# Where a transformer kernel splits the next group's input tiles: before or after the attention output stage

## The chip, the cores and the metric

The kernel runs on all 8 NeuronCores of one Trainium2 chip, every core with the same program on its own two sequences of the batch, with no exchange between cores. The metric is the device time in microseconds of the slowest core. TensorE (PE) does the matmuls, VectorE (DVE) and ScalarE (ACT) the elementwise work, GpSimd (POOL) mostly issues stores and a few loads, SyncE (SP) issues most loads.

## The reference

One post-norm transformer layer on x of shape (16, 2048, 1024), float32:

```python
def attn(x):                        # 16 heads of 64, no token-by-token scores
    q, k, v = (proj(W, b) for ...)  # x @ W.T + b
    q = exp(q - max(q, axis=-1)); k = exp(k - max(k, axis=-1))
    kv = einsum('bhsd,bhse->bhde', k, v); k_sum = sum(k, axis=seq)
    denom = einsum('bhqd,bhd->bhq', q, k_sum) + 1e-06
    y = einsum('bhqd,bhde->bhqe', q, kv) / denom[..., None]
    return y @ Wo.T + bo
def ffn(x):                         # weights quantized to -1, 0, 1
    h = relu(x @ quantize(W1).T + b1)     # 1024 -> 4096
    return h @ quantize(W2).T + b2        # 4096 -> 1024
x = layernorm(x + attn(x))
x = layernorm(x + ffn(x))
```

## The kernel before

Float32 operands of the projections are split into a bfloat16 high part and a bfloat16 rest, and each projection is the sum of three products (high by high, high by rest, rest by high). A tile is 128 tokens by 1024 features.

**Phase 1** (the first 800 us or so) makes K and V tile by tile, sums `kv` and `k_sum` for both sequences, and quantizes the FFN weights. The change doesn't touch it.

**Phase 2** runs over 16 groups (`groups`: 2 sequences by 8), each of `TG = 2` tiles, called tile 0 and tile 1 here. It is software-pipelined by one group: while group n is in its attention part, the FFN that runs in between is that of group n-1. The loop body for group n emits, in this order:

1. `emit_qproj` (L668): for each of the two tiles `proj3` (L276) issues 48 matmuls of 128x512 on `xgh`, `xgl` (the split input) and `wq_h`, `wq_l`; DVE evacuates into `qb` (L676, L680).
2. `emit_x1tr(..., tis=(1,))` (L727): the transposes of tile 1 of the previous group's normalised `x1` (PE L742), evacuated by ACT (L750) and DVE (L756).
3. `emit_ffn` (L962) of the previous group, with the softmax-like work on q (`emit_qchain_tile`) and the second layernorm of the group before that injected between its 32 chunks. It ends with DVE adding the residual (L1040, L1045).
4. `load_x_tile` (L254) twice, for the two tiles of group n+1: a DMA from SyncE into `xg` (L258), then on ACT the high part `xgh` (L262), then on DVE the rest `xgl` (L266).
5. `emit_attn_rest` (L809) of group n. First for each tile: transposes of `qs` (PE L825), evacuation to `qsT` (ACT L835), product with `kv` (PE L853), evacuation to `yTh` (ACT L864) and `yTl` (DVE L869). Then for each tile: 48 matmuls of the output projection (PE L890 to L911, the last at L907), and the first layernorm: DVE bias and residual (L917, L922, L926), DVE and ACT alternating on the statistics (L772 to L798), and at the end ACT normalising `x1` (L802).
6. `load_xt` (L659) twice (SyncE, L662): the residual input of group n+1.
7. `emit_x1tr(..., tis=(0,))`: the same transposes and evacuations as in 2, for tile 0 of group n.

Then the next turn begins with `emit_qproj` of group n+1. What the program emits for one engine is that engine's order of work: each engine takes its list from the top (`Sched.replay`), and a semaphore wait holds up all that is behind it on that engine. `emit_qproj` for tile 0 waits for the DVE event of `xgl` (`xg_state["split"]`), the later half of the split.

There are four `xgh`/`xgl` buffers and two `xg` buffers. The `xg` DMA waits only for the split that last read its buffer.

Of the kernel before, what the change touches and what calls it, by code (L numbers as in the profile page):

```python
# [60 lines left out]
def build_program(p2_groups=NG):  # L61
# [104 lines left out]
    def dma_in(sem, fn, waits=()):  # L166
        sch.op("sync", fn, waits=waits, inc=sem, inc_n=16)
        sem.n += 16
        return (sem, sem.n)
# [9 lines left out]
    def ev(eng, sem, fn, waits=()):  # L179
        es = ENG_SEM.get(eng)  # L180
        if es is not None:
            assert sem is es, f"{eng} ops must inc their engine sem"
            sw = (es, es.n)
            sch.op(eng, fn, waits=waits, inc=sem, inc_n=1, self_wait=sw)
        else:
            sch.op(eng, fn, waits=waits, inc=sem, inc_n=1)
        sem.n += 1
        return sem.n

    def silent(eng, fn, waits=()):  # L190
        es = ENG_SEM.get(eng)
        if es is not None:
            sw = (es, es.n)
            sch.op(eng, fn, waits=waits, inc=es, inc_n=1, self_wait=sw)
            es.n += 1
        else:
            sch.op(eng, fn, waits=waits)
# [461 lines left out]
    def load_xt(si, gi, ti):  # L659
        tb = ti % 2  # L660
        st2["xt_dma"][tb] = dma_in(sXT[tb], lambda e, si=si, gi=gi, ti=ti,
                                   tb=tb: e.dma_start(  # L662
            out=xt[tb][:], in_=xtm[si, gi * TG + ti, :, :]),
            waits=((sV, st2["xt_free"][tb]),))
# [3 lines left out]
    def emit_qproj(si, gi):  # L668
        for ti in range(TG):
            bp = (gi * TG + ti) % 4  # L670
            pa, pb_ = qpb[ti]
            e_qp = proj3(bp, wq_h, wq_l, pa, pb_,
                         ((sV, max(xg_state["split"][bp],
                                   st2["r1_evac"][ti])),),
                         set_tfree=True)
            silent("vector", lambda e, ti=ti, pa=pa: e.scalar_tensor_tensor(  # L676
                qb[ti][:, 0:512], pa[:, 0:512], 1.0, bq_r[:, 0:512],
                op0=OP.mult, op1=OP.add), waits=((sT, e_qp), e_bias_q))
            st2["qb_evac"][ti] = ev("vector", sV, lambda e, ti=ti, pb_=pb_:
                                    e.scalar_tensor_tensor(  # L680
                qb[ti][:, 512:1024], pb_[:, 0:512], 1.0, bq_r[:, 512:1024],
                op0=OP.mult, op1=OP.add))
    def emit_qchain_tile(si, gi, c):
        if c in (2, 3, 4):
            ti, step = 0, c - 2
        elif c in (10, 11, 12):
            ti, step = 1, c - 10
        else:
            return
        if step == 0:  # L690
            ev("vector", sV, lambda e, ti=ti: e.tensor_reduce(
                nm[ti][:].rearrange("p (h o) -> p h o", o=1),
                qb[ti][:].rearrange("p (h d) -> p h d", d=HD),
                axis=AX.X, op=OP.max, negate=True),
                waits=((sV, st2["qb_evac"][ti]),))
            e_sub = ev("vector", sV, lambda e, ti=ti: e.tensor_tensor(
                qs[ti][:].rearrange("p (h d) -> p h d", d=HD),
                qb[ti][:].rearrange("p (h d) -> p h d", d=HD),
                nm[ti][:].rearrange("p (h o) -> p h o", o=1).broadcast_to(
                    [128, H, HD]), op=OP.add),  # L700
                waits=((sT, st2["qs_free"][ti]), (sS, st2["qs_sfree"][ti])))
            e_exp = ev("scalar", sS, lambda e, ti=ti: e.activation(
                qs[ti][:], qs[ti][:], AF.Exp), waits=((sV, e_sub),))
            st2["qs_sfree"][ti] = e_exp
            st2["qc_exp"][ti] = e_exp
        elif step == 1:
            silent("vector", lambda e, ti=ti: e.tensor_tensor(
                dt[ti][:], qs[ti][:], ksrep[:], op=OP.mult),
                waits=((sS, st2["qc_exp"][ti]), st2["ksrep_dma"]))
            silent("vector", lambda e, ti=ti: e.tensor_reduce(  # L710
                den[ti][:].rearrange("p (h o) -> p h o", o=1),
                dt[ti][:].rearrange("p (h d) -> p h d", d=HD),
                axis=AX.X, op=OP.add))
        else:
            silent("vector", lambda e, ti=ti: e.tensor_scalar(
                den[ti][:], den[ti][:], EPS_DEN, None, op0=OP.add))
            silent("vector", lambda e, ti=ti: e.reciprocal(
                den[ti][:], den[ti][:]))
            e_qsc = ev("vector", sV, lambda e, ti=ti: e.tensor_tensor(
                qs[ti][:].rearrange("p (h d) -> p h d", d=HD),  # L720
                qs[ti][:].rearrange("p (h d) -> p h d", d=HD),
                den[ti][:].rearrange("p (h o) -> p h o", o=1).broadcast_to(
                    [128, H, HD]), op=OP.mult))
            st2["ksrep_free"] = e_qsc
            st2["qsc"][ti] = e_qsc
# [357 lines left out]
    def mk_ln2_injector(psi, pgi, e_r2_pair):  # L1083
        state = {}

        def inj(c):
            if c == 6:
                emit_ln_red(ot2, 0, 16, e_r2_pair[0])
                emit_ln_red(ot2, 1, 16, e_r2_pair[1])
                state["s1"] = emit_ln_seg1b(LN2_SQ, 16, st2["lnt2_free"])  # L1090
            elif c == 7:
                e_d = 0
                for ti in range(TG):
                    e_d = emit_ln_seg2(ot2, ti, LN2_SQ, 16, qs[1][:],
                                       state["s1"],
                                       ((sT, st2["qs_free"][1]),))
                st2["qs_sfree"][1] = e_d
                state["s2"] = e_d
            elif c == 9:
                state["s3"] = emit_ln_seg3(LN2_SQ, 16, state["s2"])  # L1100
            elif c == 14:
                emit_ln2_seg4_store(psi, pgi, state["s3"])
        return inj
# [4 lines left out]
    groups = [(si, gi) for si in range(NSEQ) for gi in range(p2_groups)]  # L1108
    for idx, (si, gi) in enumerate(groups):
        if gi == 0:  # L1110
            st2["ksrep_dma"] = dma_in(sKS, lambda e, si=si: e.dma_start(
                out=ksrep[:],
                in_=ksum_hbm[si, :][None, :].broadcast_to([128, D])),
                waits=(e_ksum_out[si], (sV, st2["ksrep_free"])))
        if idx == 0:
            load_xt(si, gi, 0)
            load_xt(si, gi, 1)
        emit_qproj(si, gi)
        if idx == 0:
            emit_seq_boundary(1)  # L1120
            st2["f4v"] = ev_kvevac
            st2["f5v"] = ev_kvevac
            st2["f6v"] = ev_kvevac
            st2["f7v"] = e_kr_last
        if pend is not None:
            emit_x1tr(pend[0], pend[1], tis=(1,))
            inj2 = (mk_ln2_injector(pprev[0], pprev[1], pprev_r2)
                    if pprev is not None else None)

            def inject(c, si=si, gi=gi, inj2=inj2):  # L1130
                emit_qchain_tile(si, gi, c)
                if inj2 is not None:
                    inj2(c)
            emit_ffn(pend[0], pend[1], inject=inject)
            pprev = pend
            pprev_r2 = tuple(st2["r2_ev"])
        else:
            for cc in (2, 3, 4, 10, 11, 12):
                emit_qchain_tile(si, gi, cc)
        if idx + 1 < len(groups):  # L1140
            nsi, ngi = groups[idx + 1]
            load_x_tile(nsi, ngi * TG + 0)
            load_x_tile(nsi, ngi * TG + 1)
        emit_attn_rest(si, gi)
        if idx + 1 < len(groups):
            nsi, ngi = groups[idx + 1]
            load_xt(nsi, ngi, 0)
            load_xt(nsi, ngi, 1)
        emit_x1tr(si, gi, tis=(0,))
        pend = (si, gi)  # L1150
# [86 lines left out]
```

How the kernel before makes its waits and increments, by code:

```python
    def replay(self, name, e):  # L41
        seen = {}
        for fn, waits, inc, inc_n, self_wait in self.ops[name]:
            allw = waits if self_wait is None else (waits + (self_wait,))
            for sem, val in allw:
                if val <= 0 or seen.get(id(sem), -1) >= val:
                    continue
                e.wait_ge(sem.h, val)
                seen[id(sem)] = val
            ins = fn(e)
            if inc is not None:
                ins.then_inc(inc.h, inc_n)
```

## Time and profile before

| | us |
|---|---|
| median of two timed runs | 3686.03 |
| the two runs | 3530.53 and 3841.53 |
| the profiled execution | 3528.64 |
| its span on core 5, the slowest | 3527.1 |
| spans of the eight cores | 3517.9 to 3527.1 |
| mean granted TensorE clock of the eight cores | 0.989 to 0.991 |

All durations and waits below are those of core 5 in the profiled execution unless another core is named; its 3528.64 us lie next to the faster of the two timed runs. In the page of the profile the first part gives each engine's busy time. Phase 2 fills the span from about 800 us to the end, and its sixteen groups look alike: one takes some 168 us, of which the FFN is the largest part. The last turn has an attention part, but no `load_x_tile` and no `emit_qproj` after it.

### The profile page before, as it was taken

What the parts mean: (1) busy time and instruction counts of PE and PEld (TensorE: products, weight loads), DVE (VectorE), ACT (ScalarE), POOL (GpSimd) and SP (SyncE); (2) the same over time, 40 slices, a digit from 0 to 9 for tenths busy, and PEclk for the clock granted to TensorE, in tenths of its full rate; (3) what the DMA queues carried; (4) which work ended last, traced back from release to release, by engine and by line L of the source; (5) the groups of instructions that cost most, each with busy time, mean ns of one, the idle gap of its engine ahead of it and who ended that gap; (6) DMA issues with size and microseconds to landing.
All of it is one profiled execution on the core that took longest, in us unless ns stands there. A gap on an engine that the chain in (4) does not pass through costs nothing.

```text
span 3527.1 us, 53992 instructions; the slowest of 8 cores (3517.9 to 3527.1 us)
## 1 busy us (share of the span) xinstructions
PE 3322.4 (94%) x19971; PEld 1978.2 (56%) x19971; DVE 1333.8 (38%) x1871; ACT 948.8 (27%) x1665; POOL 121.7 (3%) x253
## 2 busy tenths in 40 slices
PE   3999989997999999999999999999999999999987
PEld 1545444454656565656565656566565656565655
DVE  4665466664323233232423242423232333324221
ACT  3110000002223232323333332323232323232332
POOL 0000010010000000000000000000000000000000
PEclk9999999998999999999999999999999999999999
DMA  5553255552334242425252424333342425252423
GB/s 177 163 160 115 90 167 167 167 155 78 123 93 147 84 160 80 158 83 169 76 171 75 153 93 142 116 117 123 111 135 93 151 80 162 84 162 79 155 84 129
DMA packets 247424, 443.44 MB, mean 126 GB/s; under 512 B 22640, under 2 KB 88192, under 8 KB 247168
## 3 DMA queue, kind: packets, MB, share of 16 engines
q1 hardware_dynamic: 226688, 370.24, 33.9%
q0 software_dynamic: 20480, 69.75, 5.8%
q8 instruction: 165, 2.70, 0.3%
q14 instruction: 91, 0.75, 0.1%
HBM read 406.34 MB, written 33.56 MB: 125 GB/s over the span
## 4 chain that ended last, share of the span: by engine, by line
PE 83%; DVE 7%; ACT 4%; DMA 3%; issue 2%; DVEq 0%; ACTq 0%; POOL 0%; SPq 0%; POOLq 0%
PE p L950 23%; PE p L1000 11%; PE p L1016 10%; PE p L285 4%; PE p L297 4%; PE p L294 4%; PE p L291 4%; PE p L288 4%; PE p L305 4%; PE p L853 2%; DMA wsl<-w1r 2%; PE p L896 2%; PE p L899 2%; PE p L902 2%; PE p L893 2%
## 5 line engine op out<-in xcount | busy, mean ns | idle before, releaser
L1028 DVE SCALAR_TENSOR_TENSOR hl<-h,hh 128x256 bf16<-128x256 f32 x512 | 217.8, 425 | 1217.9 <-ACT h L1024 1209.3
L950 PE MATMUL p<-w2s,hh 128*128 128x512 bf16 x2048 | 608.9, 379 | 24.7 <-DVE hl L1028 24.4
L950 PE MATMUL p<-w2s,hl 128*128 128x512 bf16 x2048 | 609.0, 379 | 0.0
L1000 PE MATMUL p<-x1Th,w1s 128*128 128x256 bf16 x4096 | 534.1, 273 | 8.3 <-ACT x1Th L750 6.8
L1021 ACT ACTIVATE hh<-p,b_c 128x256 bf16<-128x256 f32 x512 | 242.8, 474 | 998.2 <-PE p L1011 992.5
L1000 PEld LDWEIGHTS p<-x1Th,w1s 128*128 128x128 bf16 x4096 | 398.8, 98 | 164.3 <-issue 15.8
L1016 PE MATMUL p<-x1Tl,w1s 128*128 128x256 bf16 x3584 | 478.1, 273 | 3.3 <-DVE x1Tl L756 3.3
L1016 PEld LDWEIGHTS p<-x1Tl,w1s 128*128 128x128 bf16 x3584 | 349.0, 98 | 51.0 <-issue 10.7
L950 PEld LDWEIGHTS p<-w2s,hl 128*128 128x128 bf16 x2048 | 200.2, 98 | 241.8
L950 PEld LDWEIGHTS p<-w2s,hh 128*128 128x128 bf16 x2048 | 196.1, 98 | 174.9 <-issue 43.9
L1024 ACT ACTIVATE h<-p,b_c 128x256 f32<-128x256 f32 x512 | 242.7, 474 | 49.4 <-ACT hh L1021 2.6
L508 ACT ACTIVATE kkern<-kkern 128x1024 f32<-128x1024 f32 x32 | 33.8, 1057 | 611.5 <-DVE kkern L503 611.5
L285 PE MATMUL p<-wk_h,xgh 128*128 128x512 bf16 x256 | 98.1, 383 | 68.2 <-DVE wk_l L231 53.0
L1011 PE MATMUL p<-x1Tl,w1s 128*128 128x256 bf16 x512 | 139.7, 273 | 0.0
L782 ACT ACTIVATE qs<-x,lnt 128x1024 f32<-128x1024 f32 x32 | 36.8, 1149 | 337.4 <-DVE lnt L778 337.4
L329 DVE TENSOR_REDUCE absps<-wsl 128x1 f32<-128x1024 f32 x64 | 78.1, 1220 | 96.3 <-DMA wsl<-w1r 58.2
L291 PE MATMUL p<-wk_l,xgh 128*128 128x512 bf16 x256 | 98.3, 384 | 0.0
L288 PE MATMUL p<-wk_h,xgh 128*128 128x512 bf16 x256 | 98.2, 384 | 0.0
L294 PE MATMUL p<-wk_l,xgh 128*128 128x512 bf16 x256 | 98.1, 383 | 0.0
L297 PE MATMUL p<-wk_h,xgl 128*128 128x512 bf16 x256 | 98.0, 383 | 0.0
L285 PE MATMUL p<-wv_h,xgh 128*128 128x512 bf16 x256 | 97.0, 379 | 0.0
L288 PE MATMUL p<-wv_h,xgh 128*128 128x512 bf16 x256 | 97.0, 379 | 0.0
(155 smaller groups left out, 4251.9 us busy)
## 6 DMA issues: line engine op xcount, KB each, us to landing
w1s<-w1q SPq DMA_DIRECT2D x467, 256.0 KB, 2.9
w2s<-w2q SPq DMA_DIRECT2D x467, 256.0 KB, 2.6
xg<-xfm SPq DMA_DIRECT2D x64, 512.0 KB, 6.6
wsl<-w1r SPq DMA_DIRECT2D x64, 512.0 KB, 4.3
wsl<-w2r SPq DMA_DIRECT2D x64, 512.0 KB, 4.2
xt<-xtm SPq DMA_DIRECT2D x32, 512.0 KB, 3.5
out<-ot POOLq DMA_DIRECT2D x32, 512.0 KB, 4.4
w1s<-w1q POOLq DMA_DIRECT2D x45, 256.0 KB, 3.0
```

The source lines that it names most:

```text
L285: silent("tensor", lambda e, c=c, st=st, bp=bp, wh=wh, pa=pa: e.matmul(pa[:, 0:512], xgh[bp][:, c, :], wh[:, c, 0:512], start=st, stop=Fal ...
L288: silent("tensor", lambda e, c=c, st=st, bp=bp, wh=wh, pb_=pb_: e.matmul(pb_[:, 0:512], xgh[bp][:, c, :], wh[:, c, 512:1024], start=st, st ...
L291: silent("tensor", lambda e, c=c, bp=bp, wl=wl, pa=pa: e.matmul(pa[:, 0:512], xgh[bp][:, c, :], wl[:, c, 0:512], start=False, stop=False))
L294: silent("tensor", lambda e, c=c, bp=bp, wl=wl, pb_=pb_: e.matmul(pb_[:, 0:512], xgh[bp][:, c, :], wl[:, c, 512:1024], start=False, stop=F ...
L297: silent("tensor", lambda e, c=c, sp=sp, bp=bp, wh=wh, pa=pa: e.matmul(pa[:, 0:512], xgl[bp][:, c, :], wh[:, c, 0:512], start=False, stop=sp))
L305: silent("tensor", lambda e, c=c, bp=bp, wh=wh, pb_=pb_: e.matmul(pb_[:, 0:512], xgl[bp][:, c, :], wh[:, c, 512:1024], start=False, stop=F ...
L950: stf=stf, spf=spf: e.matmul(PB[4 + 2 * ti + nci][:, 0:512], hbuf[:, ti * 128:(ti + 1) * 128], w2s[wb][:, nci * 512:(nci + 1) * 512], star ...
L1000: e.matmul(hp[:, 0:TG * 128], w1s[wb][:, fc, :], x1Th[par][:, fc, :], start=(fc == 0), stop=False), waits=w)
L1016: hp=hp: e.matmul(hp[:, 0:TG * 128], w1s[wb][:, fc, :], x1Tl[par][:, fc, :], start=False, stop=False),
L1021: e_hi = ev("scalar", sS, lambda e, c=c, cb=cb, hp=hp: e.activation(hh[cb][:], hp[:, 0:TG * 128], AF.Relu, bias=b1_c[:, c:c + 1]), waits=( ...
L1024: e_h32 = ev("scalar", sS, lambda e, c=c, cb=cb, hp=hp: e.activation(h32[cb][:], hp[:, 0:TG * 128], AF.Relu, bias=b1_c[:, c:c + 1]))
L1028: e.scalar_tensor_tensor(hl[cb][:], h32[cb][:], 1.0, hh[cb][:], op0=OP.mult, op1=OP.subtract), waits=((sS, e_h32),))
```

## The change

The two `load_x_tile` calls for group n+1 move from ahead of `emit_attn_rest` to right behind it, so that `load_x_tile` and `load_xt` now stand together. No instruction is added or removed.

```diff
@@ -1137,13 +1137,11 @@
         else:
             for cc in (2, 3, 4, 10, 11, 12):
                 emit_qchain_tile(si, gi, cc)
+        emit_attn_rest(si, gi)
         if idx + 1 < len(groups):
             nsi, ngi = groups[idx + 1]
             load_x_tile(nsi, ngi * TG + 0)
             load_x_tile(nsi, ngi * TG + 1)
-        emit_attn_rest(si, gi)
-        if idx + 1 < len(groups):
-            nsi, ngi = groups[idx + 1]
             load_xt(nsi, ngi, 0)
             load_xt(nsi, ngi, 1)
         emit_x1tr(si, gi, tis=(0,))
```

## Rows read from the trace of the kernel before

**Rows 1.** The page, part 1: busy time, share of the span, instructions.
```profile
PE 3322.4 (94%) x19971; PEld 1978.2 (56%) x19971; DVE 1333.8 (38%) x1871; ACT 948.8 (27%) x1665; POOL 121.7 (3%) x253
```

**Rows 2.** Waits of PE over the span: line, releaser, total us, times, longest.
```profile
PE p L825 <- DVE ot L1045: 28.5, 15, 2.2
PE p L853 <- ACT qb L835: 16.0, 17, 4.9
...
PE p L825 <- DVE qs L719: 9.3, 1, 9.3
PE p L853 <- DVE ot L1045: 8.7, 13, 1.0
```

**Rows 3.** The moved instructions after 820 us: count, ns min/median/max, first and last start.
```profile
L262 ACT ACTIVATE xgh<-xg x30: 1056/1056/1057, 838.4 to 3182.5; 128x1024 bf16<-128x1024 f32 x30
L266 DVE SCALAR_TENSOR_TENSOR xgl<-xg,xgh x30: 1225/1225/1227, 843.1 to 3189.0; 128x1024 bf16<-128x1024 f32 x30
```

**Rows 4.** Timeline, entry of one attention stage: start, us, engine, line [idle <-releaser].
```profile
1341.45 1.06 ACT L262 ACTIVATE xgh<-xg 128x1024 bf16<-128x1024 f32 x1 [0.75 <-DMA xg<-xfm]
...
1342.94 1.06 ACT L262 ACTIVATE xgh<-xg 128x1024 bf16<-128x1024 f32 x1 [0.43 <-DMA xg<-xfm]
...
1345.66 1.65 PE L825 MATMUL p<-ident,qs 128*128 128x128 f32 x8 [2.23 <-DVE ot L1045]
...
1346.61 0.60 ACT L835 ACTIVATE qb<-p 128x512 f32<-128x512 f32 x1 [2.62 <-PE p L825]
1347.21 2.55 DVE L266 SCALAR_TENSOR_TENSOR xgl<-xg,xgh 128x1024 bf16<-128x1024 f32 x2
...
1350.42 0.69 DVE L869 SCALAR_TENSOR_TENSOR yTl<-p,yTh 128x512 bf16<-128x512 f32 x1 [0.65 <-ACT yTh L864]
```

**Rows 5.** Timeline, entry of the first group's attention stage.
```profile
838.43 2.21 ACT L262 ACTIVATE xgh<-xg 128x1024 bf16<-128x1024 f32 x2
...
841.47 3.75 PE L853 MATMUL p<-qb,kv 128*128 128x128 f32 x16 [4.90 <-ACT qb L835]
```

**Rows 6.** Timeline, end of the same attention stage as Rows 4: PE.
```profile
1374.57 1.04 PE L742 MATMUL p<-ident,x 128*128 128x128 f32 x8
...
1375.44 0.38 PE L285 MATMUL p<-wq_h,xgh 128*128 128x512 bf16 x1
```

**Rows 7.** Timeline, the same stretch: ACT and DVE.
```profile
1374.97 0.69 DVE L917 SCALAR_TENSOR_TENSOR x<-p,bo_r 128x512 f32<-128x512 f32 x1 [3.01 <-PE p L907]
...
1382.48 1.24 ACT L802 ACTIVATE x<-x,lnt 128x1024 f32<-128x1024 f32 x1 [0.48 <-DVE lnt L798]
1383.82 1.29 ACT L750 ACTIVATE x1Th<-p 128x512 bf16<-128x512 f32 x2
...
1384.58 1.49 DVE L756 SCALAR_TENSOR_TENSOR x1Tl<-p,x1Th 128x512 bf16<-128x512 f32 x2 [2.25 <-ACT x1Th L750]
```

**Rows 8.** Timeline, end of the last group's attention stage.
```profile
3391.09 1.49 DVE L756 SCALAR_TENSOR_TENSOR x1Tl<-p,x1Th 128x512 bf16<-128x512 f32 x2 [2.25 <-ACT x1Th L750]
3391.93 1.94 PE L742 MATMUL p<-ident,x 128*128 128x128 f32 x8 [9.81 <-DVE x1Tl L756]
```

**Rows 9.** Stretches of the last group: us, busy (x) per engine, PEclk, DMA, GB/s.
```profile
3386.00:3387.00 1.00, 0.00 (x0) 0.00 (x0) 0.14 (x1) 0.70 (x1) 0.00 (x0) 1.00 0.00 0
...
3388.00:3389.00 1.00, 0.00 (x0) 0.00 (x0) 0.16 (x1) 0.42 (x3) 0.00 (x0) 0.50 0.00 0
...
3392.00:3394.00 2.00, 1.96 (x9) 1.50 (x10) 0.65 (x2) 0.60 (x1) 0.00 (x0) 0.50 0.00 0
```

**Rows 10.** Timeline of PE, the first projection of the kernel, core 5.
```profile
52.99 0.59 PE L285 MATMUL p<-wk_h,xgh 128*128 128x512 bf16 x1 [52.99 <-DVE wk_l L231]
...
55.84 0.38 PE L288 MATMUL p<-wk_h,xgh 128*128 128x512 bf16 x1
56.06 0.38 PE L291 MATMUL p<-wk_l,xgh 128*128 128x512 bf16 x1
```

**Rows 11.** The same on core 2.
```profile
53.45 0.58 PE L285 MATMUL p<-wk_h,xgh 128*128 128x512 bf16 x1 [53.45 <-DVE wk_l L231]
53.82 0.63 PE L288 MATMUL p<-wk_h,xgh 128*128 128x512 bf16 x1
54.25 0.63 PE L291 MATMUL p<-wk_l,xgh 128*128 128x512 bf16 x1
...
58.92 0.38 PE L288 MATMUL p<-wk_h,xgh 128*128 128x512 bf16 x1
```

## The prediction

> **What bounds the kernel now.** I read the page's busy table first. TensorE is busy for 94% of the span, DVE 38%, ACT 27% [rows 1]. So the time is a sum over TensorE's list, and an edit that leaves the list alone can act only through its waits: those it removes, and those it makes. Then the table of PE's waits. At the entry of the attention stage, where the moved instructions stand now, PE waits for the FFN residual (L1045), for the ACT evacuation L835, and once for the q chain L719: 28.5 + 16.0 + 9.3 + 8.7 = 62.5 us in the whole run [rows 2]. No row names `xgh` or `xgl` as releaser in phase 2. Then the timeline at both ends of one attention stage, to see what the split is hidden behind now, and what would hide it at its new place.
>
> **What moves.** 15 of the 16 turns have the two `load_x_tile` calls, so 30 ACT instructions of 1.056 us (L262), 30 DVE instructions of 1.225 us (L266) [rows 3], and 30 `xg` DMAs on SyncE. For SyncE nothing changes: `emit_attn_rest` issues nothing on it, so its order is the same, and so is what each DMA waits for (the split that last read the buffer, a whole group earlier). The loads start when they started before: the data are in `xg` before the entry [rows 4] and just lie there longer. POOL is not touched. What moves is ACT and DVE work only.
>
> **At the old place it costs PE nothing.** In the stage shown, ACT does the first split at 1341.45 and ends the second at 1344.00. The next ACT instruction, L835, can't start before 1346.61, since it waits for PE's L825, which itself waits until 1345.66 for DVE's L1045 [rows 4]. The ACT split lies in a hole of 2.6 us that stays a hole without it. On DVE the two L266 end at 1349.76; the next instruction L869 starts at 1350.42 after 0.65 us of waiting for ACT's `yTh` [rows 4]. The hole there hides it too. So the gain at the entry is nothing for 14 of 15 groups. In the first group there is no FFN in front: ACT's two splits (838.43, 2.21 us) run while L853 has been waiting 4.90 us for the evacuation L835 behind them [rows 5]. There up to 2.3 us come free; part is given back, since tile 1's q chain on DVE is late next. I take 2 us, once. The bounds of the gain: 0, and 62.5 us, if every wait at the entry vanished.
>
> **At the new place it stands behind the layernorm.** Behind `emit_attn_rest` the ACT and DVE lists continue like this: all of tile 1's bias, residual, statistics and normalisation, then the splits. PE's list is the output projection, 8 transposes L742 of tile 0, and then the next q projection, whose first matmul waits for `xgl` of tile 0. Before, this wait was long satisfied: L742 starts at 1374.57, and L285 at 1375.44 with no idle [rows 6]. ACT and DVE meanwhile work through the layernorm of tile 1, which starts when the output projection has ended: L917 at 1374.97, and the last step L802 at 1382.48 for 1.24 us, ending at 1383.72 [rows 7]. Before, PE ran the q projection over this chain; that was its cover. Now PE has nothing to run. Step by step:
>
> - `xgh` tile 0 takes the ACT slot that L750 has now, 1383.82, and ends 1.056 us later, at 1384.88 [rows 3, 7].
> - DVE follows ACT by 0.16 us: L750 starts at 1383.82 and ends after about 0.60, L756 starts at 1384.58 [rows 4, 7] (0.60 is what L835, of the same shape, takes). So `xgl` runs from 1385.04 to 1386.27.
> - PE follows DVE by 0.15 us: in the last group the first of the two L756 ends at 3391.09 + 0.69 = 3391.78, and L742, which waits for it, starts at 3391.93 [rows 4, 8] (0.69 is L869, of the same shape). I take 0.15 to 0.25: PE restarts at about 1386.45.
> - The stall is 1386.45 - 1375.44 = 11.0 us. It hangs on fixed durations, so it repeats in each group: 15 x 11.0 = 165 us (162 to 170 with 10.8 and 11.3).
>
> That a stall of this kind is real can be seen in the last group, which has no q projection behind its attention stage: PE waits 9.81 us for the end of the same chain [rows 8].
>
> The second tile's split ends some 1.3 us after the first and is needed only after 48 matmuls. The evacuations L750 and L756 of tile 0 come some 2 to 3 us later on ACT and DVE; their reader is the FFN, two tiles of projection later. No further wait follows from them: cost 0. If that cover were gone, it would be 2 x 0.60 + 2 x 0.69 us.
>
> The Trainium skill says (TensorE: Matmul & The Clock Gate, Part 1, on engine queue depths) that ACT and DVE are strict first-in first-out queues, and that only PE may pull something forward, and that only weight loads. By that rule neither the split can overtake the layernorm nor can PE do later matmuls first, so the stall stands in full; without it the sum would be 0. The trace agrees: L750's input was ready when PE's L742 ended, at 1375.61, but it starts at 1383.82, right behind L802 [rows 6, 7].
>
> **The clock.** In the last group's stall the granted clock is 1.00 (2.4 GHz) until 3387, some 5 us after PE stopped, then 0.50 (1.2 GHz), and it is still 0.50 while PE has been working again from 3391.93 to 3394 [rows 8, 9]. A stall of 11.0 us should do the same 15 times. What the return costs with dense 128x512 matmuls is seen at the kernel's first projection: at the lower level they start 0.43 us apart, at the upper 0.22 [rows 10, 11]. On core 5 seven of them take from 52.99 to 55.84, which is 2.85 us where 7 x 0.22 = 1.54 would do, a loss of 1.3 us [rows 10]. On core 2 thirteen take from 53.45 to 58.92, 5.47 in place of 2.86 us, a loss of 2.6 us [rows 11]; the other cores lie between. I take the middle, 2.0 us: 15 x 2.0 = 30 us (20 to 39).
>
> **The sum.** 165 + 30 - 2 = +193 us on the profiled execution's 3528.64 us gives 3722 us, 5.5% more. That execution stands beside the faster of the two timed runs (3530.53); the median of 3686.03 is a mean of this with one of 3841.53, and I take no part of that disturbance into the forecast.
>
> **The rivals.**
>
> - *The stall, with a dearer clock.* If the lower clock also meets the short waits at the entry of each stage, as PE's L825 of 1.65 us against the 1.04 of the like L742 shows for one group [rows 4, 6], each of 15 entries could lose as much as the cheapest return above, 1.3 us: +20 us. With the upper stall and the upper price of the return, that is 3528.6 + 170 + 39 + 20 = 3758 us. Against it: the mean clock is 0.99 on all cores, so such entries are rare now.
> - *The order does not bind.* If the split at its new place were done before PE needs it, the time stays at 3529. That would need the chain L917 to L802 to be over when PE has finished the transposes; it starts 0.4 us after the projection's end and lasts 8.75 us (1374.97 to 1383.72) against 0.87 us of transposes [rows 6, 7]. It would take an order of work on ACT or DVE other than the emitted one.
> - *Relief at the entry wins, and the kernel gets faster.* The place is the entry of `emit_attn_rest`: ACT and DVE are free 2.1 and 2.5 us earlier there, and evacuate sooner. The price is limited by PE's waits there, 62.5 us in all, or 4.2 us per group [rows 2]: 3466 us, 1.8% less, if all vanished and the new place cost nothing. It decides from 13.0 us per group on (11.0 + 2.0), three times what there is to win. Against it: the holes shown above [rows 4].
>
> **How the numbers follow.** The stall with its common clock cost, 3700 to 3745: 0.86. The dearer clock, up to 3765 and beyond: 0.07. Order not binding, around 3529: 0.04. Relief at the entry: 0.02, of which half would be beyond 2%. Something between, half the stall, near 3625: 0.01. The predicted time is that of the first, 3722. Its low bound: 3528.6 + 162 + 20 - 2 = 3709, less some 8 us for how executions scatter (3700); the high bound is the dear clock's 3758 plus the same scatter, 3765. A measurement of this kernel tells changes of about 2% from none. Slower by over 2%: 0.86 + 0.07 + 0.01 = 0.94; within 2%: 0.05; faster: 0.01.
>
> **What would show it right or wrong.** In the trace of the changed kernel PE's L285 should have 15 waits for DVE `xgl` L266, near 11 us each; L262 of tile 0 should start 0.1 us behind L802; L835, L853 and L825 at the entry should wait as long as before; PE's busy time should rise by a few tens of us (matmuls at 0.50), and the mean clock fall from 0.99 to some 0.97 (15 times some 10 us at half, counting the idle part, are 150 us, and half of that is 2% of 3722). The forecast is wrong if L285 waits less than 10 us, if the clock doesn't fall in the stall, or if waits at the entry shrink by more than 2 us in groups other than the first.

## The result and the profile after

The changed kernel takes 3732.23 us (median of 12 runs) against 3533.56 us for the kernel before (median of 10): a ratio of 1.0567, 95% interval 1.0549 to 1.0585, so slower by 5.7%. Of both kernels some runs are disturbed, with the cores of a die at a lower clock and the time up to 4148 us; all ratios, and the times of the experiments, leave those out, the two medians here do not. The forecast was 3722 us.

The page of the kernel after, first line and part 1 (the profiled core is core 0 here, core 5 in the trace of before):

```profile
span 3730.1 us, 54018 instructions; the slowest of 8 cores (3717.2 to 3730.1 us)
...
PE 3362.0 (90%) x19971; PEld 1984.2 (53%) x19971; DVE 1333.1 (36%) x1871; ACT 948.9 (25%) x1665; POOL 120.9 (3%) x253
```

Same instruction counts, same busy time of DVE, ACT and POOL as in [rows 1]. PE is busy for 39.6 us more, and the span is 203 us longer. The rest of it is waiting. The table of PE's waits of the kernel after (line, releaser, total us, times, longest):

```profile
PE p L285 <- DVE xgl L266: 162.7, 15, 11.2
...
PE p L825 <- DVE ot L1045: 28.5, 15, 2.2
...
PE p L853 <- ACT qb L835: 14.4, 18, 2.6
...
PE p L825 <- DVE qs L719: 9.5, 2, 9.3
PE p L853 <- DVE ot L1045: 9.0, 14, 1.0
```

The top row is new: 15 waits of the next q projection for the input split, together 162.7 us. The four below are those of [rows 2] and moved by less than 2 us. The chain that ended last, of the kernel after, at one of the 15 places (start, us, what):

```profile
1051.58 0.23 PE p L907
1052.04 0.70 DVE x L917
1052.83 0.70 DVE x L922
1053.63 1.24 DVE x L926
1054.96 1.23 DVE lnt L772
1056.85 1.25 ACT qs L782 x2
1059.54 1.25 ACT x L802
1060.87 1.06 ACT xgh L262
1062.10 1.24 DVE xgl L266
1063.47 0.59 PE p L285
1064.05 0.43 PE p L288
1064.48 0.43 PE p L291
1064.90 0.43 PE p L294
```

Read it from the top: the output projection ends, DVE and ACT pass the layernorm of tile 1 between them, then comes the split, and only then the projection, which has nothing to do with that layernorm. Its first matmuls then start 0.43 us apart, twice the 0.22 of the upper clock. Busy times of the engines and the granted clock (the third number from the right) at the same place:

```profile
1052.00:1054.00 2.00, 0.67 (x7) 0.43 (x4) 1.76 (x3) 0.00 (x0) 0.00 (x0) 1.00 0.00 0
1054.00:1056.00 2.00, 0.00 (x0) 0.00 (x0) 1.90 (x2) 0.00 (x0) 0.00 (x0) 0.80 0.06 12
1056.00:1063.00 7.00, 0.00 (x0) 0.00 (x0) 1.70 (x6) 4.92 (x7) 0.00 (x0) 0.50 0.20 71
1063.00:1068.00 5.00, 4.53 (x11) 1.60 (x12) 2.93 (x4) 1.27 (x3) 0.00 (x0) 0.50 0.00 0
1069.00:1070.00 1.00, 1.00 (x7) 0.41 (x6) 0.00 (x0) 0.00 (x0) 0.00 (x0) 1.00 0.00 0
```

The clock falls from 1.00 to 0.50 within the wait, and it is still at 0.50 while PE works from 1063 to 1068; at 1069 it is back at 1.00. And the length of a turn, from the timeline of DVE (the L917 of tile 1 in the first and in the last group):

```profile
871.46 0.69 DVE L917 SCALAR_TENSOR_TENSOR x<-p,bo_r 128x512 f32<-128x512 f32 x1 [3.28 <-PE p L742]
...
3584.83 0.69 DVE L917 SCALAR_TENSOR_TENSOR x<-p,bo_r 128x512 f32<-128x512 f32 x1 [2.66 <-PE p L907]
```

(3584.83 - 871.46) / 15 = 180.9 us a turn; in the kernel before the same two start at 870.28 and 3381.48, 167.4 us a turn. Over the fifteen turns that is 202.2 us more, about the 203 us of the spans.

### The profile page after: what moved, and what is told of

The parts are those of the page before. It is cut to its first block, busy times and chain, and to the rows that moved or that the text cites. A ratio compares the mean times of both kernels' runs of the same rounds, so it can differ in the third digit from the quotient of the medians.

```text
span 3730.1 us, 54018 instructions; the slowest of 8 cores (3717.2 to 3730.1 us)
## 1 busy us (share of the span) xinstructions
PE 3362.0 (90%) x19971; PEld 1984.2 (53%) x19971; DVE 1333.1 (36%) x1871; ACT 948.9 (25%) x1665; POOL 120.9 (3%) x253
## 4 chain that ended last, share of the span: by engine, by line
PE 78%; DVE 10%; ACT 5%; DMA 3%; issue 3%; DVEq 0%; ACTq 0%; POOL 0%; SPq 0%; POOLq 0%
PE p L950 22%; PE p L1000 11%; PE p L1016 9%; PE p L285 4%; PE p L291 4%; PE p L288 4%; PE p L294 4%; PE p L297 4%; PE p L305 3%; DMA wsl<-w1r 2%; PE p L853 2%; PE p L896 1%; PE p L899 1%; PE p L890 1%; PE p L902 1%
## 5 line engine op out<-in xcount | busy, mean ns | idle before, releaser
L285 PE MATMUL p<-wq_h,xgh 128*128 128x512 bf16 x256 | 105.3, 411 | 162.7 <-DVE xgl L266 162.7
L285 PE MATMUL p<-wk_h,xgh 128*128 128x512 bf16 x256 | 98.7, 386 | 70.1 <-DVE wk_l L231 55.2
L676 DVE SCALAR_TENSOR_TENSOR qb<-p,bq_r 128x512 f32<-128x512 f32 x32 | 22.1, 691 | 308.7 <-PE p L302 308.7
L285 PEld LDWEIGHTS p<-wq_h,xgh 128*128 128x128 bf16 x256 | 26.6, 104 | 198.8 <-issue 173.9
L750 ACT ACTIVATE x1Th<-p 128x512 bf16<-128x512 f32 x64 | 38.2, 597 | 351.6 <-PE p L742 347.0
L266 DVE SCALAR_TENSOR_TENSOR xgl<-xg,xgh 128x1024 bf16<-128x1024 f32 x64 | 78.4, 1225 | 81.0 <-ACT xgh L262 77.0
L288 PE MATMUL p<-wq_h,xgh 128*128 128x512 bf16 x256 | 104.7, 409 | 0.0
```

Of the source, the lines that this page charges most:

```text
L285: silent("tensor", lambda e, c=c, st=st, bp=bp, wh=wh, pa=pa: e.matmul(pa[:, 0:512], xgh[bp][:, c, :], wh[:, c, 0:512], start=st, stop=Fal ...
L288: silent("tensor", lambda e, c=c, st=st, bp=bp, wh=wh, pb_=pb_: e.matmul(pb_[:, 0:512], xgh[bp][:, c, :], wh[:, c, 512:1024], start=st, st ...
```

## The experiments

Each is told as a diff against the kernel after, unless it says otherwise; `...` marks what is left out. Three theories stood at the outset. The first is the prediction's: TensorE waits for the split, which stands behind the layernorm of tile 1 on ScalarE and VectorE, and it pays again for the clock that falls in the wait. The second: the clock costs nothing of its own. The third: it is leaving the entry of the attention stage that costs, wherever the split goes.

**fill: the wait filled with matmuls.**

```diff
         emit_x1tr(si, gi, tis=(0,))
+        if idx + 1 < len(groups):
+            for k in range(48):
+                silent("tensor", lambda e, k=k: e.matmul(
+                    p4[:, 0:512], yTh[1][:, k % NP, :], wo_h[:, k % NP, 0:512],
+                    start=True, stop=True),
+                    waits=((sS, st2["f4s"]),) if k == 0 else ())
```

> The changed kernel with 48 matmuls of 128x512 put into TensorE's list behind the transposes of tile 0, before the q projection of the next group, in 15 turns. They write a free PSUM bank and their result is not used; nothing is left out. 48 x 0.216 = 10.4 us, less than the 10.8 us for which TensorE stands still there in the changed kernel. Theory (the slowdown is the wait for xgl of 10.8 us a turn, plus about 2.5 us a turn for the granted clock, which falls in the wait): the wait for xgl shrinks to about 0.4 us, but the time lost to it stays, since the filling only takes its place; the clock stays at 1.00, so 15 x 2.5 = 38 us come back: 3732 - 38 = 3694 us. Rival A (the clock costs nothing of its own, the other 40 us come from elsewhere in the turn): 3732 us. Rival B (the wait is not for the split, TensorE is held back by something that takes its own time): the 10.4 us of filling come on top, 3732 + 15 x 10.4 = 3888 us.

Measured: 3702.8 and 3705.4 us, ratio 1.048 (1.0455 to 1.0505) to the kernel before. The wait for the split, from the table of PE's waits of fill (core 2):

```profile
PE p L285 <- DVE xgl L266: 7.3, 15, 0.8
```

720 matmuls of 128x512 more, and the kernel is 29 us faster than the changed one. Rival B is out: the filling takes the place of the wait and adds nothing to it. Rival A is out too: the clock does cost something of its own. But 29 us is less than the 38 expected. The busy table of fill by stretches shows that the place itself is repaired (first row, 1.00 all through), and what came up elsewhere (the other rows, the entry of the attention stage two turns later):

```profile
1052.00:1062.00 10.00, 9.68 (x45) 4.21 (x43) 4.47 (x8) 5.18 (x8) 0.00 (x0) 1.00 0.17 54
...
1380.00:1382.00 2.00, 1.37 (x9) 1.16 (x7) 0.69 (x1) 1.19 (x2) 0.00 (x0) 0.65 0.75 246
1382.00:1385.00 3.00, 3.00 (x20) 3.00 (x20) 0.69 (x1) 1.00 (x2) 0.00 (x0) 0.66 0.00 0
```

At the entry PE has the short waits of [rows 2], and in some turns the clock dips there for a few microseconds. On core 2 of fill nine turns last 178.1 to 178.4 us and six 179.4 to 180.2; each of the six has 1.3 to 2.0 us more. The kernel before has two such turns (168.7 and 168.5 us; the others 166.7 to 167.5), the kernel after one (182.4). The six are 1.7 us longer than the nine on average, so five more of them are some 9 us, the missing part of the 38.

**mid: the splits between the two layernorms.**

```diff
...
             emit_ln1_tile(x1buf, ti, par, e_r1)
+            if ti == 0 and nxt is not None:
+                load_x_tile(nxt[0], nxt[1] * TG + 0)
+                load_x_tile(nxt[0], nxt[1] * TG + 1)
...
-            load_x_tile(nsi, ngi * TG + 0)
-            load_x_tile(nsi, ngi * TG + 1)
```

> The changed kernel with the two splits one tile earlier: behind the layernorm of tile 0 and before that of tile 1. Theory (only the layernorm of tile 1 ahead of the splits makes them late): xgh of tile 0 can start when the layernorm of tile 0 has ended, about 1.3 us before TensorE is through with the output projection; the splits of both tiles run in that order, so xgl of tile 0 ends about 0.5 us after TensorE wants it. Wait 0.4 to 0.8 us a turn, no fall of the clock, 15 x 0.6 = 9 us over the kernel before: about 3541 us. Rival (what costs is that the splits are no longer at the entry of the attention stage, wherever they go): 3732 us.

Measured: 3543.7 us, from a single run, so there is no interval; 3541 was expected. PE's waits for the split (core 7):

```profile
PE p L285 <- DVE xgl L266: 7.7, 15, 0.9
```

One layernorm less ahead of the split takes back 189 of the 199 us, though the splits are as absent from the entry as in the changed kernel. So it is not leaving the entry that costs.

**tile1_only: the first tile's load and split back at the old place.**

```diff
+        if idx + 1 < len(groups):
+            nsi, ngi = groups[idx + 1]
+            load_x_tile(nsi, ngi * TG + 0)
         emit_attn_rest(si, gi)
         if idx + 1 < len(groups):
-            nsi, ngi = groups[idx + 1]
-            load_x_tile(nsi, ngi * TG + 0)
             load_x_tile(nsi, ngi * TG + 1)
```

> The changed kernel with the load and split of tile 0 back at their old place; only those of tile 1 stay behind the attention stage. Theory: the first q projection (48 x 0.216 = 10.35 us) now covers the layernorm chain; xgl of tile 1 ends at the time at which xgl of tile 0 ended in the changed kernel, 10.8 to 11.0 us after TensorE is free, so that only 0.5 to 0.7 us a turn are left as a wait, without a fall of the clock: 3534 + 10 = 3544 us. Rival (half of the moved work, so half of the cost): about 3633 us.

Measured: 3544.8 to 3548.9 us, ratio 1.0038 (1.0022 to 1.0054), that is 13 us over the kernel before, where 10 were expected. PE's waits for the split are 7.3 us here (15 times, at most 0.8), and the clock dips at the entry of five attention stages on every core, where the kernel before has none to two. Half of the moved work is left at the new place, and a fifteenth of the cost: it isn't the amount of work that costs but whether a projection lies over it.

**dve_part_only: ScalarE's half of the split back at the old place.** `load_x_tile` is cut in three functions here (DMA, `xgh`, `xgl`).

```diff
...
+            for t in range(TG):
+                load_x_tile_dma(nsi, ngi * TG + t)
+                load_x_tile_hi(nsi, ngi * TG + t)
         emit_attn_rest(si, gi)
...
-            load_x_tile(nsi, ngi * TG + 0)
-            load_x_tile(nsi, ngi * TG + 1)
+            load_x_tile_lo(nsi, ngi * TG + 0)
+            load_x_tile_lo(nsi, ngi * TG + 1)
```

> The changed kernel with the loads and ScalarE's half of the split (xgh) back at their old place; only VectorE's half (xgl) stays behind the attention stage. Theory: VectorE's list is free 0.1 us behind its last layernorm step L798, which ends 7.36 us after L917's start; ScalarE's normalisation (1.24 us) and xgh (1.06 us) with their handovers are no longer ahead. xgl of tile 0 ends 2.6 us earlier than in the changed kernel: the wait is 8.2 to 8.4 us a turn, long enough for the clock to fall. 3732 - 15 x 2.6 = 3693 us, if the return of the clock costs the same 2.5 us. Rival (ScalarE's order is what binds, VectorE's does not): about 3534 us.

Measured: 3683.6, 3686.9 and 3687.5 us, and a profiled execution of 3728.0; ratio 1.0458 (1.0384 to 1.0532, wide for the last of the four). In the profiled one the slowest core got to phase 2 some 49 us later than core 0, so core 0's trace is shown (PE's waits; the lines are 28 further down in this kernel):

```profile
PE p L313 <- DVE xgl L296: 124.3, 15, 8.6
```

8.3 us a turn in place of 10.8: the ScalarE work ahead of the split (normalisation and `xgh`) and its handovers were 2.5 us of the wait. The other 8.3 are the layernorm up to VectorE's last step, and `xgl`. Both engines' order counts. The return of the clock cost 1.9 us a turn here, not 2.5.

**later: the splits behind two more evacuations.**

```diff
-            load_x_tile(nsi, ngi * TG + 0)
-            load_x_tile(nsi, ngi * TG + 1)
+            load_x_tile_dma(nsi, ngi * TG + 0)
+            load_x_tile_dma(nsi, ngi * TG + 1)
             load_xt(nsi, ngi, 0)
             load_xt(nsi, ngi, 1)
         emit_x1tr(si, gi, tis=(0,))
+        if idx + 1 < len(groups):
+            for t in range(TG):
+                load_x_tile_hi(nsi, ngi * TG + t)
+                load_x_tile_lo(nsi, ngi * TG + t)
```

> The changed kernel with the two splits one step later still: behind the transposes of tile 0 and their evacuations (L750, L756). The loads are issued where the changed kernel issues them. Theory: two more evacuations on ScalarE (1.38 us with their handovers) are now ahead of xgh of tile 0, so the wait for xgl grows from 10.8 to about 12.2 us a turn; the clock has already fallen and costs the same 2.5 us: 3732 + 15 x 1.4 = 3753 us. Rival (the wait is set by something that ends at a fixed time, a load or VectorE's list, and not by what is ahead on ScalarE): 3732 us.

Measured: 3742.5 to 3747.5 us, ratio 1.0604 (1.0574 to 1.0634). PE's waits for the split (core 4):

```profile
PE p L313 <- DVE xgl L296: 183.6, 15, 12.6
```

12.2 us a turn, the expected 1.4 more. The time rose by some 14 us in place of 21; the return of the clock cost only 2.0 us a turn here (1.3 to 2.95).

**fill24: the wait filled by half.** The loop of fill with `range(24)`.

> The kernel of the run called fill with 24 matmuls in place of 48 (5.2 us of the 10.8 us wait filled, 5.6 us idle left). Nothing is left out. Theory: the time from the end of the output projection to the q projection is the same 10.8 us a turn, and only the clock differs. In the last group of the kernel before the granted clock fell 5 us after TensorE had stopped, and in the changed kernel 3 us after, so in an idle stretch of 5.6 us it should fall in most turns and then cost the same 2.5 us on return: 3715 to 3732 us. Rival (the price of the clock grows with the length of the idle stretch): about half of it, or 3713 us and less, with fewer than 7 slow matmuls at each return.

Measured: 3732.0 to 3735.1 us, ratio 1.0572 (1.0549 to 1.0594), the same as the changed kernel and just above what was expected. PE's waits for the split (core 5):

```profile
PE p L285 <- DVE xgl L266: 85.0, 15, 6.0
```

That is 5.7 us a turn, and behind it 8 to 13 matmuls run at the lower clock, 2.4 us a turn. Half the idle time pays the full price of the clock; with 0.5 us idle (fill) none of 15 returns had a slow matmul. The rival is out.

**entry_banks: the waits at the entry, without the change.** Against the kernel before, for tile 0 only (the semaphore waits that belong to the banks change with them):

```diff
-                bankQ = p4 if rr == 0 else p5
+                if ti == 0:
+                    bankQ = p2 if rr == 0 else p3
+                else:
+                    bankQ = p4 if rr == 0 else p5
...
-                bankY = p6 if rr == 0 else p7
+                if ti == 0:
+                    bankY = p0 if rr == 0 else p1
+                else:
+                    bankY = p6 if rr == 0 else p7
```

> The kernel before with one edit at the entry of the attention stage, where TensorE waits 62.5 us in all: for tile 0 the transposes L825 write into PSUM banks 2 and 3 and the product with kv L853 into banks 0 and 1, which are free by then, in place of banks 4 to 7, which VectorE's residual (L1040, L1045) must empty first. The work is the same. Theory (those waits are for the banks, and the input split has no part in them, neither before nor after the change): L825 follows the FFN's last matmul at once, and the entry gets shorter by 1.5 to 3 us a turn: 3534 - 15 x 2.2 = 3501 us, with 3490 to 3512 as bounds. Rival (the wait moves to the next handover, L853 for the evacuation L835 or the output projection for yTl, which still stands behind the residual and the splits on VectorE): less than 0.5 us a turn, 3527 us or more.

Measured: 3508 to 3511 us, ratio 0.9937 (0.9915 to 0.9958): faster than the kernel before by 0.6%. PE's waits for L1045 (28.5 + 8.7 us) are gone, so they were for the PSUM banks. Part of the 37 us comes back in other waits, of which these are rows of its table (L840 is the L835 of before, core 6):

```profile
PE p L864 <- ACT qb L840: 22.7, 31, 4.9
...
PE p L905 <- DVE yTl L880: 13.9, 14, 1.3
```

The first was 16.0 us before, the second is new. That leaves 17 us won in this table, and the ratio says 22. The clock dips at no entry on any of the eight cores here, which is part of the rest; what else is in it was not traced. The timeline of entry_banks (core 6, VectorE and TensorE):

```profile
1347.07 2.56 DVE L266 SCALAR_TENSOR_TENSOR xgl<-xg,xgh 128x1024 bf16<-128x1024 f32 x2
1349.72 2.28 DVE L880 SCALAR_TENSOR_TENSOR yTl<-p,yTh 128x512 bf16<-128x512 f32 x3
...
1351.57 0.38 PE L905 MATMUL p<-wo_h,yTh 128*128 128x512 bf16 x1 [1.33 <-DVE yTl L880]
```

Here the input split does stand in the way: `yTl` starts right behind it, with no idle time between, where in [rows 4] it still waited 0.65 us for `yTh`. Moving the split away from the entry is worth something in this kernel, if it isn't moved too far.

**between and banks_between: the split behind y, ahead of the output projection.** In `emit_attn_rest`, once in the kernel before, once in entry_banks:

```diff
+        if nxt is not None:
+            load_x_tile(nxt[0], nxt[1] * TG + 0)
+            load_x_tile(nxt[0], nxt[1] * TG + 1)
         x1buf = x1[par]
         e_r1 = 0
...
-            load_x_tile(nsi, ngi * TG + 0)
-            load_x_tile(nsi, ngi * TG + 1)
```

> The kernel before with the two splits of the next group moved only past the first half of the attention stage: behind the evacuations of y (L864, L869) of both tiles, ahead of the output projection and both layernorms. Nothing is left out. Theory: VectorE and ScalarE are idle there for some 9 us while TensorE runs the output projection, so there is no wait for xgl and no fall of the clock; at the entry the splits were hidden already in all groups but the first, so only some 2 us are won once: 3529 to 3534 us beside 3534, no difference that can be measured. Rival A (the splits do slow the entry in every group): 15 x 1 us or more, 3519 us and less. Rival B (being emitted later costs in itself): over 3600 us.

Measured: 3527.6 to 3537.4 us, ratio 0.9986 (0.9959 to 1.0013), no difference. The table of waits names no `xgl`. So leaving the entry costs nothing that can be measured, and wins nothing either. The dips of the clock blur this run: one core has them at a single entry, another at six.

> The same placement together with the edit of the run called entry_banks (tile 0 of the entry uses PSUM banks 0 to 3). In that run TensorE waited 13.9 us (14 times, up to 1.3) for yTl, which VectorE starts only when both xgl are done: there the splits at the entry are no longer hidden. Theory: these 13.9 us and some 2 us of the first group go: 3510 - 16 = 3494 us, 3488 to 3500. Rival (yTl waits for the FFN residual and for yTh anyway, which end at nearly the same time): 3505 us or more.

Measured: 3494.7 us, ratio 0.987 (0.9831 to 0.9909), 1.3% faster than the kernel before. The 13.9 us of waiting for `yTl` are gone from the table. This version is faster than both kernels.

## Why the prediction was right

**The wait.** Predicted 11.0 us a turn from the start of L917 plus fixed durations; measured 10.8 (11.1 to 11.2 in two turns), 162.7 us in all for a predicted 165. From L917 to the restart it is 1063.47 - 1052.04 = 11.43 us in the chain above, where the steps gave 1386.45 - 1374.97 = 11.48. The table counts the wait from the end of the transposes. In the kernel before L285 started 0.17 us ahead of that end, 0.47 us behind L917 [rows 6, 7]; now it starts 11.43 us behind L917, so it starts 11.0 us later, as predicted. mid, tile1_only, dve_part_only and later move this wait to 0.5, 0.5, 8.3 and 12.2 us, each within 0.1 us of what the same addition of steps gives. That the wait is owed to the place behind tile 1's layernorm is shown by these four together with between.

**The clock.** The fall in each wait was right, its price was the mis-sized term: 2.0 us a turn predicted, 2.5 measured (2.0 to 2.8 on core 0), 38 us in all for 30. From the timeline of PE after the wait shown above:

```profile
1063.47 0.59 PE L285 MATMUL p<-wq_h,xgh 128*128 128x512 bf16 x1 [10.80 <-DVE xgl L266]
...
1068.91 0.38 PE L288 MATMUL p<-wq_h,xgh 128*128 128x512 bf16 x1
```

Thirteen intervals take 5.44 us where 13 x 0.216 = 2.81 would do: 2.6 us lost. The prediction took the middle of its two cases [rows 10, 11]; here most of the fifteen lie near the upper one. In dve_part_only and later the mean was 1.9 and 2.0 us. It doesn't follow the length of the idle stretch (5.7 and 10.8 us: 2.4 and 2.5; 8.3 and 12.2 us: 1.9 and 2.0). What sets it within the range was not settled.

**The entry.** Predicted: nothing in 14 groups, some 2 us in the first. Between and the unchanged waits show the first; in the first group L853 waits 2.60 us for L835 where it waited 4.90 [rows 5], so 2.3 us come free there. From ScalarE's last instruction ahead of that entry, L702, to the L917 of tile 1 it is 31.1 us in the kernel after and 33.0 in the kernel before, so 1.9 us are kept. The rows, the first two from the kernel after, the last two from the one before:

```profile
840.36 1.06 ACT L702 ACTIVATE qs<-qs 128x1024 f32<-128x1024 f32 x1 [7.56 <-DVE qs L696]
842.25 3.75 PE L853 MATMUL p<-qb,kv 128*128 128x128 f32 x16 [2.60 <-ACT qb L835]
...
837.28 1.06 ACT L702 ACTIVATE qs<-qs 128x1024 f32<-128x1024 f32 x1 [7.56 <-DVE qs L696]
870.28 0.69 DVE L917 SCALAR_TENSOR_TENSOR x<-p,bo_r 128x512 f32<-128x512 f32 x1 [2.56 <-PE p L907]
```

**The sum.** 15 x 11.0 + 15 x 2.5 = 202.5 us, for the 202.2 us by which the fifteen turns are longer. With the 2 us of the first group that is 200, beside 199 in the medians; the two profiled spans differ by 203, mostly because core 0 of the kernel after came to the first L702 3 us later than core 5 of the kernel before (840.36 and 837.28). The forecast of 193 was low by the clock term.

**The rivals.** "The order does not bind" and "relief at the entry" are out by the table of waits. Of the dearer clock half is true: the dips at the entry exist (six turns of fifteen in fill, 1.7 us each), but the changed kernel has one or two on each core, and the kernel before none to two. The mean clock fell to 0.96, where 0.97 was forecast.

## What to carry over

An engine's list is a promise about order: before moving work behind something, ask what that something waits for, and who waits for the moved work. Here 4.6 us of cheap, hidden work stood behind a chain of 8.75 us on two engines that starts only when the bottleneck has run dry, and cost 13.5 us a turn. Look for the stretch in which the engines that do the work are idle and the bottleneck is busy; here it lay half a stage earlier, and paid only after the waits next to it had been removed.

## What the runs showed of the hardware

Filling a wait with useless matmuls made the kernel 0.8% faster, 3703 for 3732 us: idle time of TensorE is dearer than it looks, here by 2.5 us on 10.8. Filling half of it gave nothing back. And short waits at the entry, of up to 2.2 us, which mostly leave the clock alone, brought it down at 0 to 6 of 15 entries, differently in kernels whose instructions there are the same, and differently on the cores of one run (1 to 6 in between). With the waits for the PSUM banks gone (entry_banks, banks_between), no entry had such a dip on any core. Why the number varies stays open.
